# Projecting dt and two tiles of the next mixer inside the expert-choice block

### What is the reference?

```python
zxbcdt = x @ W_in + b_in
z = zxbcdt[..., :INNER]                        # 1024 columns
xBC = zxbcdt[..., INNER:INNER + CONV_DIM]      # 1280 columns: ten tiles of 128
dt = zxbcdt[..., -N_HEADS:]                    # 64 columns
xBC = silu(causal_conv4(xBC) + conv_b)         # depthwise, four taps
dt = clip(softplus(dt + dt_bias), DT_MIN, DT_MAX)
a_cum = cumsum(-exp(A_log) * dt, axis=-1)      # in chunks of 128 tokens
...
y = y * silu(z)
```

### What was edited?

The matmuls of dt and of the first two xBC tiles leave the mixer. They are issued in the setup block for the first sequence, and at the end of TensorE's part of the expert block for the next one, there after a wait for the input and for w_xbc; the expert block of the last sequence issues them too. In the mixer TensorE begins with the third xBC tile, then come the running sums and the first gate tile. ScalarE takes three tiles out before it reads the sums, and its gate tiles now follow even xBC tiles instead of odd ones: between the sigmoid of the expert weights and the first tap of the odd tile that follows, one even tile less is handled.

```diff
--- before.py
+++ after.py
@@ -61,6 +61,7 @@
 MIX_TOP, MIX_OUT = 1, 3
 MIX_PAIR = (1, 2, 2, 2, 2)
 MIX_LAST = 3
+AHEAD = 2
 MIX_GROUPS = (8, 11, 14)
 MIX_SCAN = sum(MIX_PAIR) + MIX_LAST
 MIX_STEPS = MIX_SCAN + NT * (MIX_TOP + len(MIX_GROUPS)) + (NT - 1) * MIX_OUT
@@ -255,9 +256,32 @@
     eng.dma_start(m.x[:], d["x"][bass.ds(b, 1)].rearrange("a (t p) n -> p (a t) n", p=P)).then_inc(done, 16)
 
 
+def xbc_tile(nc, m, c):
+    w_xbc = m.slotA[:, 0:KT * XBC].rearrange("p (k n) -> p k n", k=KT)
+    for k in range(KT):
+        mm = nc.tensor.matmul(m.bank[c % 2][:], w_xbc[:, k, c * P:(c + 1) * P], m.xT[:, k, :],
+                              start=(k == 0), stop=(k == KT - 1))
+    return mm
+
+
+def project_ahead(nc, m):
+
+    for t in range(NT):
+        for k in range(KT):
+            nc.tensor.matmul(m.bank[4][:, t * NH0:(t + 1) * NH0], m.xT[:, k, t * P:(t + 1) * P],
+                             m.w_dt[:, k, :], start=(k == 0), stop=(k == KT - 1))
+    for c in range(AHEAD):
+        xbc_tile(nc, m, c)
+
+
 def setup(nc, d, m, sem):
 
     with nc.Block() as block:
+        @block.tensor
+        def _(pe):
+            pe.wait_ge(sem("w0_in"), (5 + INNER_T) * 16)
+            project_ahead(nc, m)
+
         @block.sync
         def _(sp):
             sp.dma_start(m.cols[:], d["cols"]).then_inc(sem("par_in"), 16)
@@ -392,11 +416,11 @@
 def mixer_order():
 
     order = []
-    for c in range(XBC_T):
+    for c in range(AHEAD, XBC_T):
         order.append(("x", c))
-        if c % 2:
-            order.append(("z", c // 2))
-    return order + [("z", c) for c in range(XBC_T // 2, INNER_T)]
+        if c % 2 == 0:
+            order.append(("z", (c - AHEAD) // 2))
+    return order + [("z", c) for c in range((XBC_T - AHEAD) // 2, INNER_T)]
 
 
 def mixer_heads(g):
@@ -442,7 +466,6 @@
         stat = sb("s_stat", [P, 6], F32, st)
         mv = sb("s_mv", [P, NT, 2], F32, st)
         rs = sb("s_rs", [P, NT], F32, st)
-        w_xbc = m.slotA[:, 0:KT * XBC].rearrange("p (k n) -> p k n", k=KT)
         w_z = m.slotB[:].rearrange("p (k n) -> p k n", k=KT)
         w_o = m.slotC[:].rearrange("p (k n) -> p k n", k=INNER_T)
 
@@ -450,7 +473,7 @@
             @block.sync
             def _(sp):
                 beside.load(sp)
-                sp.wait_ge(sem("s_mm"), XBC_T)
+                sp.wait_ge(sem("s_mm"), XBC_T - AHEAD)
                 beside.rounded(sp, 0)
                 sp.dma_start(m.slotA[:].bitcast(BF16)[:, 0:KT * FF], m.wq8[0]).then_inc(sem("f_gate_in"), 16)
                 sp.wait_ge(sem("s_z_mm"), INNER_T)
@@ -462,19 +485,10 @@
 
             @block.tensor
             def _(pe):
-                for t in range(NT):
-                    for k in range(KT):
-                        mm = nc.tensor.matmul(bank[4][:, t * NH0:(t + 1) * NH0], m.xT[:, k, t * P:(t + 1) * P],
-                                              m.w_dt[:, k, :], start=(k == 0), stop=(k == KT - 1))
-                mm.then_inc(sem("s_dt_mm"), 1)
                 for kind, c in mixer_order():
                     if kind == "x":
-                        if c >= 2:
-                            pe.wait_ge(sem("s_pre"), c - 1)
-                        for k in range(KT):
-                            mm = nc.tensor.matmul(bank[c % 2][:], w_xbc[:, k, c * P:(c + 1) * P], m.xT[:, k, :],
-                                                  start=(k == 0), stop=(k == KT - 1))
-                        mm.then_inc(sem("s_mm"), 1)
+                        pe.wait_ge(sem("s_pre"), c - 1)
+                        xbc_tile(nc, m, c).then_inc(sem("s_mm"), 1)
                     else:
                         if c == 0:
                             pe.wait_ge(sem("s_adt"), 1)
@@ -609,7 +623,8 @@
                 act.wait_ge(sem("s_pad"), 1)
 
                 def before_conv(c):
-                    act.wait_ge(sem("s_mm"), c + 1)
+                    if c >= AHEAD:
+                        act.wait_ge(sem("s_mm"), c + 1 - AHEAD)
                     if c >= 4:
                         act.wait_ge(sem("s_cv"), c - 3)
                     A(pre[:, c % 4, TAPS - 1:], bank[c % 2][:], ACT.Identity, bias=col(m, "b_xbc", c)).then_inc(sem("s_pre"), 1)
@@ -629,7 +644,7 @@
 
                 for c in range(XBC_T):
                     before_conv(c)
-                    if c == 1:
+                    if c == AHEAD:
                         act.wait_ge(sem("s_dec_in"), 1)
                         tot = bank[5][:, NT * NH0:].rearrange("p (t h) -> p t h", t=NT)
                         A(ecs[:], bank[5][:, 0:NT * NH0].rearrange("p (t h) -> p t h", t=NT), ACT.Exp)
@@ -639,12 +654,14 @@
                         nc.scalar.copy(csT[:, 0, :], bank[6][:]).then_inc(sem("s_cs_hi"), 1)
                     if c >= 2:
                         after_conv(c - 2)
-                    if c % 2:
-                        beside.act(act, MIX_PAIR[c // 2])
-                        gate(c // 2)
+                    if c >= AHEAD and c % 2 == 0:
+                        beside.act(act, MIX_PAIR[(c - AHEAD) // 2])
+                        gate((c - AHEAD) // 2)
                 for c in (XBC_T - 2, XBC_T - 1):
                     after_conv(c)
-                for c in range(XBC_T // 2, INNER_T):
+                beside.act(act, MIX_PAIR[-1])
+                gate(INNER_T - MIX_LAST - 1)
+                for c in range(INNER_T - MIX_LAST, INNER_T):
                     beside.act(act, 1)
                     gate(c)
                 nc.scalar.preload_act_table_set(LN_EXP)
@@ -707,7 +724,6 @@
                 V = nc.vector
 
                 V.memset(csT[NH0:, 1, :], 0.0).then_inc(sem("s_pads"), 1)
-                dve.wait_ge(sem("s_dt_mm"), 1)
                 V.tensor_tensor(dt[:], bank[4][:, 0:NT * NH0].rearrange("p (t h) -> p t h", t=NT),
                                 over(m.dtb[:], NT), ALU.add).then_inc(sem("s_dt_used"), 1)
                 dve.wait_ge(sem("s_dt_used"), 1)
@@ -1754,6 +1770,10 @@
                     down(t)
                 query(NT - 1)
                 score(NT - 1)
+                for i in (4, 0, 1):
+                    B.fill(pe, ("ahead", i), i)
+                pe.wait_ge(sem("w_in"), 3 * 16)
+                project_ahead(nc, m)
 
             @block.sync
             def _(sp):
```

### What did one profiled run look like?

One profiled execution on the slowest core, in us unless ns is written; L12 is line 12 of the kernel. 1 busy time (PEld: TensorE's weight loads), 2 busy tenths in 40 slices (PEclk: granted clock), 3 DMA queues, 4 the chain that ended last, 5 costly groups with the idle time before them and its releaser, 6 DMA issues. The chain is left out here.

```text
span 4232.6 us, 84315 instructions
## 1 busy us (share of the span) xinstructions
PE 3535.9 (84%) x33462; PEld 2389.4 (56%) x33462; DVE 2824.7 (67%) x7569; ACT 1436.5 (34%) x3885; POOL 1571.7 (37%) x1492
## 2 busy tenths in 40 slices
PE   6889899878887899897877889987878788987776
PEld 3544488774443387794443468786444357877111
DVE  4753534267976767576878667756897676757666
ACT  3532333225432433233441343322551333322222
POOL 2311211024454523231647243321646353322776
PEclk9999899899998889898989979988999888988655
DMA  4121000143455423344447323343545432244898
GB/s 141 61 73 60 20 3 3 75 153 129 131 159 187 139 70 91 101 165 153 143 124 239 129 83 89 114 144 131 172 123 180 176 107 81 84 165 169 304 307 278
DMA packets 105895, 556.04 MB, mean 131 GB/s; under 512 B 19600, under 2 KB 19984, under 8 KB 97936
## 3 DMA queue, kind: packets, MB, share of 16 engines
q0 software_dynamic: 81920, 402.72, 30.1%
q1 hardware_dynamic: 20976, 143.08, 8.9%
q10 hardware_dynamic: 2592, 4.72, 0.3%
HBM read 541.54 MB, written 8.91 MB: 130 GB/s over the span
## 5 line engine op out<-in xcount | busy, mean ns | idle before, releaser
L2011 POOL DMA_INDIRECT ring<-experts_dram,idx x786 | 811.3, 1032 | 1323.2 <-DVE xr L2075 1074.8
L2075 DVE SCALAR_TENSOR_TENSOR xr<-ring,sum_w,xr 128x512 f32<-128x512 f32 x778 | 603.9, 776 | 101.9 <-ACT sum_w L2038 94.8
L2048 DVE CUSTOM_DVE_ANT_0 ring<-ring,ht 128x256 f32<-128x256 f32 x786 | 396.7, 505 | 68.1 <-DMA ring<-experts_dram,idx 61.2
L688 ACT ACTIVATE s_pre<-bank,s_ncs 128x128 f32<-128x128 f32 x1024 | 285.9, 375 | 170.9 <-PE bank L523 129.9
L1221 PE MATMUL bank<-g_work 64*64 64x64 f32 x9728 | 327.6, 222 | 3.0 <-issue 3.0
L1221 PEld LDWEIGHTS bank<-g_work 64*64 64x64 f32 x9728 | 316.4, 138 | 12.8 <-issue 11.1
L1368 ACT COPY g_work<-bank 128x512 f32<-128x512 f32 x288 | 156.2, 588 | 382.7 <-PE bank L1221 382.7
L767 DVE TENSOR_TENSOR s_cv<-s_pre,s_g 128x512 f32<-128x512 f32 x256 | 196.6, 805 | 39.5 <-ACT s_pre L688 39.1
L1582 DVE TENSOR_TENSOR g_work<-bank,level 128x512 f32<-128x512 f32 x160 | 107.4, 688 | 132.1 <-PE bank L1221 132.1
L367 DVE SCALAR_TENSOR_TENSOR g_work<-g_work,cols 128x512 f32<-128x512 f32 x192 | 131.0, 747 | 95.2 <-ACT g_work L1337 95.0
L875 PE MATMUL bank<-slotC,f_f 128*128 128x512 bf16 x576 | 138.7, 395 | 53.3 <-POOL f_f L993 53.3
(11 more groups left out here) (363 smaller groups left out, 7438.2 us busy)
## 6 DMA issues: line engine op xcount, KB each, us to landing
ring<-experts_dram,idx POOLq DMA_INDIRECT x864, 4.4
slotA<-w_xbc_dram SPq DMA_DIRECT2D x5, 2560.0 KB, 9.1
slotB<-w_z_dram SPq DMA_DIRECT2D x5, 2048.0 KB, 13.6
slotC<-w_o_dram SPq DMA_DIRECT2D x5, 2048.0 KB, 18.0
slotA<-w_qkv_dram SPq DMA_DIRECT2D x4, 2048.0 KB, 8.8
slotB<-w_qkv_dram SPq DMA_DIRECT2D x4, 2048.0 KB, 15.1
slotC<-w_z_dram SPq DMA_DIRECT2D x4, 2048.0 KB, 8.4
slotA<-w_o_dram SPq DMA_DIRECT2D x4, 2048.0 KB, 8.8
```

The costliest lines, as they stand in the source:

```text
L688: ins = A(lb[:, n % LB, i, :], bank[n % 2][:, i * P:(i + 1) * P], ACT.Exp, bias=ncs[:, t, h:h + 1])
L2011: self.nc.gpsimd.indirect_dma_start(out=self.s.rows[:, n % EBUF, i, :], out_offset=None, in_=self.d["experts"], in_offset=bass.IndirectOff ...
L2048: self.nc.vector.tensor_tensor_reduce(out=down, in0=down, in1=self.m.ht[:, t, :], scale=1.0, scalar=0.0, op0=ALU.mult, op1=ALU.add, accum_ ...
L2075: self.nc.vector.scalar_tensor_tensor(x, self.s.rows[:, n % EBUF, i, DP:], self.s.w[:, n % EBUF, i:i + 1], x, ALU.mult, ALU.add).then_inc( ...
```

### What were the times without the change?

| what | value |
|---|---|
| time, median of 3 runs | 4266.99 us (4260.61 to 4274.73) |
| the profiled execution: its own time | 4234.69 us |
| the profiled execution: span | 4232.6 us, mean granted TensorE clock 0.876 |
| busy in the span: TensorE matmul, VectorE, ScalarE, GpSimd | 84%, 67%, 34%, 37% |
| w_xbc into slotA, issue to landing, median of 5 | 9.1 us |
| mixer's first matmul in the first sequence | 31.16 us into the span |

### What happened to the run time?

Run time stayed within half a per cent, down by 0.37%.

| | before | after |
|---|---|---|
| median of 13 runs | 4269.76 us (4256.53 to 4279.28) | 4250.78 us (4232.28 to 4267.73) |
| ratio after / before, 95% interval | | 0.9963 (0.9949 to 0.9977) |
| the profiled execution: time, span | 4234.69 us, 4232.6 us | 4245.54 us, 4243.8 us |

The change made the kernel 10 to 22 us faster, 15.8 us by the ratio (0.0037 of 4270). The two profiled executions stand the other way round: that of before is quicker than each of its 13 timed runs. Their spans therefore say nothing about the change; what can be compared is the stretch in which the kernels differ, whose lengths repeat within 0.5 to 0.7 us from one later mixer to the next in these two traces.

What follows compares the result with a forecast made beforehand. VectorE was taken to set the pace from the convolution on; three borders at about 6.5 us gain 19.5 us, less 6.5 us in the first sequence and 1.6 us at the end: about 11 us, 4255 us (4237 to 4272, eight times in ten).

Steps and rivals of the forecast that it cites:

- the total: Whole kernel: net gain of about 11 us, predicted time 4255 us; chance 0.44 of faster by over 0.3%.
- the larger term: New order on ScalarE: of VectorE's 5.9 us of waits per mixer for the first tap, 4.5 to 5 us go.
- Which engine sets the pace: In the mixer, from the convolution's start on, VectorE sets the pace.
- The head of the mixer: Mixer's start at each border: 1.5 us gained, with the third tile taking 6.8 us and the sums slower at half clock.
- The first sequence: Setup: nothing covers 15.4 us of matmuls; sums about 10.5 us later, less about 4 us from shorter waits: 6.5 us lost.
- The borders and the end: Matmuls wait for w_xbc: mixer starts about 1.6 us later at each border, and the last expert block ends 1.6 us later.

### Why the total held and the larger term did not

**The cause.** The main cause of the gain is that 14.9 us of TensorE work (dt and two tiles) leave the mixer of the second, third and fourth sequence, where TensorE is the path, for a time in which it idled. At the last border between two sequences they come back as 8.9 us: from mixer start to scan start it was 78.1 us before and 69.2 us after. What is missing can be read off: 3.3 us in which TensorE waits for the first tile to be taken out, 2.2 us because the third tile runs mostly at half clock (5.7 us; at full clock a tile takes 3.4 to 3.5), 0.5 us more waiting for a gate tile near the end; 14.9 - 3.3 - 2.2 - 0.5 = 8.9. Of these 8.9 us the border takes 1.6 back, as the mixer starts later. With the new order and nothing moved the kernel took 4267.37 us, ratio 1.0011 (0.9992 to 1.0031), and its mixers were no shorter (79.3 us on average in the later three, 78.3 before).

**Which engine sets the pace: wrong.** The prediction said that VectorE sets the pace from the start of the convolution on, and counted 4.5 to 5 us per mixer from shorter waits of VectorE as the larger term. The waits did fall, 5.9 to 2.3 us in the last mixer. But they fell to 2.3 us as well where the order alone was changed and nothing moved, and gained nothing. And with the matmuls moved but the sums put ahead of the third tile they were 6.3 us, longer than before, and the later mixers still 6.0 us shorter each than before (216.9 instead of 234.9 us for three). The waits followed from xBC tiles that TensorE delivered late. TensorE sets the pace there. The sign was in the profile before: TensorE was busy 55.45 of the 56 us behind the first gate tile, VectorE 47.3.

**The head of the mixer: right in kind, too small.** Predicted were 1.5 us per border, after 1.6 us of later start. Mixer start to the convolution's start went from 20.6 to 14.6 us at the last border, and the mixer starts 1.6 us later after VectorE's last step: 4.4 us net (6.8 and 4.2 us at the other two). The prediction charged the third tile 6.8 us at half clock and the sums half clock too. The clock had risen 9.5 us after the first matmul before the change; this time it was full 4.3 us after the third tile began, so the tile took 5.7 us and the sums 2.0.

**The first sequence: right in size, in part by luck.** Predicted was a loss of 6.5 us: sums 10.5 us later, 4 us regained from shorter waits of VectorE. The sums came 10.7 us later (57.4 instead of 46.7), the scan 7.2 us (118.7 instead of 111.5). The 3.5 us between them were not won from the waits: one tile of TensorE work, 3.4 us, now stands ahead of the sums and no longer behind them. With the order alone the waits of the first mixer fell as far (8.7 to 5.4 us in both), and it stayed as long as before (80.4 beside 80.2 us). With the matmuls kept out of setup the scan began at 110.9; the timed runs of that kernel, 4249.51 us, are not told apart from the change.

**The borders and the end: right but for the first border.** The mixer should start 1.6 us later at each border and the last expert block end 1.6 us later. After VectorE's last step the starts came 0.0, 1.2 and 1.6 us later; at the first border the matmuls ended before VectorE did (963.8 against 964.0). At the end VectorE went on 5.8 us after its last step in the expert block instead of 4.0: 1.8 us lost, and 4.0 us again in the kernel that moved nothing.

**The sum.** In the traces the three later mixers gain 26.9 us, borders lose 2.7, the first sequence 7.3 (14.8 later start, 7.5 shorter mixer) and the end 1.8: 15.1 us gained, measured 15.8 (9.8 to 21.8), predicted about 11 net (4255 us; 4250.78 measured). That the total came out near is luck in part: the head was counted too small and the waits were counted at all, and these two errors go against each other.

**The new order.** In the traces it is worth something only together with the move: the third tile fills the time in which VectorE and ScalarE work out the decay times, and lets TensorE start 3.3 us into the mixer; against the old order the stretch from the mixers' starts to their scans, with the borders, is about 6 us shorter, with the setup's part and without it. In the times this is not settled. With the matmuls moved and the sums ahead of the third tile the kernel took 4265.73 us, ratio 0.9996 (0.9980 to 1.0012). But with the old order and the first sequence's part kept out of setup it took 4252.12 us, ratio 0.9963, as fast as the change.

**Open.** With the move alone (old order, setup included) the stretch is 10.5 us shorter than before, 9.0 with the end, and the time the same (ratio 1.0000, 0.9986 to 1.0015). The rest of the program up to VectorE's last step in the last expert block took between 3540 and 3578 us in the eight traces, a spread wider than all differences here; a single trace can't show whether something in it answers to the order. Of the five kernels that moved the matmuls and have several runs, the two with no clear gain in time (the move alone, and the sums ahead of the third tile) also had the lower mean granted clock over their runs, 0.8733 and 0.8735; the other three had 0.8746 to 0.8747. Among runs of one kernel, 0.001 of mean clock goes along with about 2.8 us, so by this estimate the clock could stand for 3 to 4 of the missing 9 us. Why it was lower, and where the others went, stays open.

### What carries over to other kernels?

Before counting an engine's waits as gain, look in the same stretch for the engine that has no gaps: here VectorE waited 5.9 us and TensorE was 99% busy, and shorter waits gained nothing. Work moved into an idle time returns less than it weighs when the engine then waits for the next hand-over (here 14.9 us moved, 8.9 us shorter); fill that wait with the piece that needs the fewest other engines (here a further tile, not the sums: 2.9 to 3.1 us per mixer). A program's first pass has no idle time of a predecessor to use: look at it by itself.

### What did the runs show that was not expected?

Three VectorE operations on 128x256 f32 grew from 0.42, 0.29 and 0.43 us to 1.2, 1.2 and 1.4 us (medians) while GpSimd added 128x512 f32 tiles, and went back to 0.42, 0.29 and 0.43 us when the additions were put later. Before the change dt reached VectorE only after the additions had ended. In the change each slowed operation ended 0.15 to 0.3 us behind the end of an addition. The Trainium skill, SBUF — State Buffer, section "SBUF: two separate sides", describes the port pair of VectorE and GpSimd as an exclusive lock that the loser waits for; the rows agree with that for these three, while the operation that reads dt from the accumulator kept its 0.42 us beside the additions. A fourth, which combines two tiles and starts as one of the additions ends, took 0.47 us instead of 0.43.

Equal code took different times where TensorE's clock differed. The first sequence's delta rule, in the change and in the kernel without the setup's part (windows around the same work, 6 us apart; PEclk third from the right):

```profile
632.00:652.00 20.00, 19.60 (x83) 11.47 (x83) 7.50 (x25) 4.31 (x14) 3.74 (x3) 0.66 0.00 1
```

```profile
626.00:646.00 20.00, 19.27 (x135) 11.82 (x132) 11.08 (x34) 6.89 (x20) 5.05 (x4) 0.91 0.00 1
```

With a mean granted clock of 0.66 instead of 0.91, TensorE got through 83 matmuls instead of 135 in 20 us; a group of four of 128x512 took up to 3.78 us, and 1.98 us at the higher clock. Over the 13 runs of the change the mean clock of a run and its time go together (correlation -0.81): the quickest, 4232.28 us, had 0.880. So the clock goes along with a good part of the 14 to 36 us by which executions of one kernel lie apart (kernels with 7 runs or more); that it causes them no run shows. This is why the stretch was read and not the span.
